# A fused two-layer transformer on one core: one weight product folded, index steps interleaved, two reads reshaped

**Trace summary.** The page is one execution under the profiler, slowest core; times in us unless marked ns, Lnnn a source line. Parts: engine busy times, 40 slices in busy tenths (PEclk is TensorE's granted clock), DMA queues, the critical chain, the costliest instruction groups (busy, mean ns, idle before and its releaser), DMA issues. The chain is left out here.

```text
span 549.0 us, 10865 instructions
## 1 busy us (share of the span) xinstructions
PE 471.2 (86%) x4169; PEld 359.1 (65%) x4169; DVE 365.0 (66%) x808; ACT 261.5 (48%) x583; POOL 254.4 (46%) x233
## 2 busy tenths in 40 slices
PE   2888879999899899998899789983899889599963
PEld 0576547888688678886676343572787766499952
DVE  2647657888578687885477744499688986734423
ACT  7247764434243244334367443173777755134430
POOL 5026543464444367776656200007777027236650
PEclk9989999999999999999999989995899999989985
DMA  4545748000000012222200000049311002699217
GB/s 154 206 168 210 285 151 227 0 1 2 0 0 1 1 39 62 67 63 72 65 4 3 1 0 1 1 133 391 107 31 29 5 12 106 209 295 280 84 61 229
DMA packets 24723, 51.53 MB, mean 94 GB/s; under 512 B 4264, under 2 KB 16705, under 8 KB 23520
## 3 DMA queue, kind: packets, MB, share of 16 engines
q1 hardware_dynamic: 18704, 40.62, 21.9%
q0 software_dynamic: 5968, 10.22, 6.1%
HBM read 43.99 MB, written 12.37 MB: 103 GB/s over the span
## 5 line engine op out<-in xcount | busy, mean ns | idle before, releaser
L755 PE MATMUL ps<-x_split,gate_up_split 128*128 128x512 f32 x384 | 96.3, 393 | 0.1
L755 PEld LDWEIGHTS ps<-x_split,gate_up_split 128*128 128x128 f32 x384 | 72.0, 188 | 17.1 <-issue 1.5
L2205 POOL DMA_INDIRECT wbig<-new_kv,prepi x40 | 43.4, 1084 | 68.4 <-DMA new_kv<-work 56.5
L946 POOL TENSOR_TENSOR gate_up_split<-wbig,gate_up_split 128x768 fp32r<-128x768 f32 (+1 forms) x24 | 41.5, 1732 | 52.4 <-ACT gate_up_split L884 52.3
L866 DVE TENSOR_TENSOR hidden_split<-work,hidden_split 128x512 fp32r<-128x512 f32 x34 | 37.8, 1112 | 23.1 <-ACT hidden_split L935 23.1
L2137 POOL DMA_INDIRECT chosen<-work,wbig x31 | 30.5, 984 | 31.8 <-ACT work L2116 16.7
L935 ACT ACTIVATE hidden_split<-work 128x512 fp32r<-128x512 f32 x34 | 21.4, 630 | 50.0 <-DVE work L861 50.0
L777 PE MATMUL ps<-hidden_split,down_split 128*128 128x512 f32 x160 | 42.5, 395 | 2.7 <-issue 1.4
L952 POOL TENSOR_TENSOR down_split<-wbig,down_split 128x384 fp32r<-128x384 f32 (+1 forms) x24 | 29.1, 1213 | 25.9 <-ACT down_split L891 25.8
L2205 POOL DMA_INDIRECT wbig<-in_cache_dram,prepi x32 | 33.5, 1047 | 7.6 <-issue 7.1
L777 PEld LDWEIGHTS ps<-hidden_split,down_split 128*128 128x128 f32 x160 | 29.8, 188 | 10.7 <-issue 4.3
(11 more groups left out here) (356 smaller groups left out, 1160.3 us busy)
## 6 DMA issues: line engine op xcount, KB each, us to landing
work<-in_wE_dram SPq DMA_DIRECT2D x1, 5376.0 KB, 19.6
wbig<-in_wF_dram SPq DMA_DIRECT2D x3, 1664.0 KB, 7.2
sorted<-wmid SPq DMA_DIRECT2D x1, 3999.0 KB, 17.3
wbig<-in_wG_dram SPq DMA_DIRECT2D x1, 3072.0 KB, 10.6
wbig<-in_wE_dram SPq DMA_DIRECT2D x6, 384.0 KB, 3.9
wbig<-chosen SPq DMA_DIRECT2D x8, 256.0 KB, 5.2
wbig<-sorted SPq DMA_DIRECT2D x1, 1935.0 KB, 12.9
wmid<-in_wE_dram SPq DMA_DIRECT2D x5, 384.0 KB, 5.8
```

The costliest lines, as they stand in the source:

```text
L755: mm = nc.tensor.matmul(o, self.gus[:, w % 2, a, 2 * m + k, :], self.xs[:, b, k, n * HALF:(n + 1) * HALF], start=(k == 0 and a == b), stop ...
L946: nc.gpsimd.tensor_tensor(self.gus[:, k % 2, 1, 0:self.gu_chunks], self.gate_up[:, :, j * P:(j + 1) * P], self.gus[:, k % 2, 0, 0:self.gu_ ...
L2205: return nc.gpsimd.indirect_dma_start(dst, None, table, bass.IndirectOffsetOnAxis(ap=rows.bitcast(U32), axis=0), **({} if bound is None el ...
```

**Starting point.**

| what | before |
|---|---|
| time, median of 3 | 550.5 us (550.47 to 551.21) |
| time of the profiled execution | 550.97 us |
| its span in the trace | 549.0 us |
| busy PE / DVE / ACT / POOL | 471.2 / 365.0 / 261.5 / 254.4 us |
| chain that ended last: PE / DVE / issue / DMA | 24% / 12% / 2% / 2% of the span |
| PE clock granted, 524 to 549 us | 0.67 of full speed |

**Reference program.**

```python
x = x + attn(mix(x))                                    # layer 0, first half
x = x + ffn(lora_ffn(x))                                # layer 0, second half
# layer 1: second attention, then retrieval from memory banks
o   = softmax(causal(q @ k.T * beta / 4)) @ v           # 16 heads of 16
y   = o @ Wo_cond.T                                     # output projection of the second attention
q   = y @ Wq_attn.T                                     # query projection of the retrieval
s   = elu(q) + 1
a   = (s @ memories[n]) / clip(s . memory_norms[n])     # 4 banks, combined by weights
x   = x + combined @ Wo_attn.T                          # y is used nowhere else
# layer 1: paged attention z, then a mixture of experts over z
z = paged_attention(x)
w, idx = top2(softmax(z @ Wr.T + bias))                 # 16 experts, 2 per token
x = x + sum_k w[k] * expert[idx[k]](z) + shared_expert(z)
```

**Change tried.** First, the output weights of the second attention and the query weights of the retrieval are multiplied into one matrix on TensorE (`fold_query`, after the keys of the second 256 tokens and before the first scores), VectorE copies the product over the old query weights, and `lin_query` reads attT. `out_rows` and the copies into yT are gone in the second attention. Second, `over_vector` becomes a generator of seven pieces, which the shared expert's VectorE code calls after each of its x_lo, hidden and h_lo operations. Third, the sorted rows come in by four transfers, of 1, 5, 10 and 15 tiles. Fourth, results are scattered to 2 * token + choice, so that a token's two rows are adjacent, and read back by four transfers in place of eight.

```diff
-    token = (np.arange(P)[:, None] + P * np.arange(2 * NT)[None, :]).astype(pad.dtype)
+    token = (2 * (np.arange(P)[:, None, None] + P * np.arange(NT)[None, None, :])
+             + np.arange(2)[None, :, None]).reshape(P, 2 * NT).astype(pad.dtype)
...
-    f["wB"] = np.concatenate([chunks(i["L1_cond_" + n].T) for n in ("Wq", "Wk", "Wv", "Wo")], axis=1)
+    f["wB"] = np.concatenate([chunks(i["L1_cond_" + n].T) for n in ("Wq", "Wk", "Wv")] + [chunks(i["L1_cond_Wo"])], axis=1)
...
                     keys(1)
+                    self.first_wait(pe)
                     pe.wait_ge(sem(self.in_ready[0]), self.in_ready[1] + 4)
...
                 weigh(4)
-                out_rows(0, 0)
                 if self.beside_tensor:
-                    out_rows(0, 1)
                     weigh(5)
                     self.beside_tensor(pe, 0)
                     weigh(6)
                     self.beside_tensor(pe, 1)
+                    weigh(7)
                 else:
...
-                keep_projection(0)
                 if self.beside_vector:
                     self.beside_vector(dve)
-                keep_projection(1)
+                else:
+                    keep_projection(0)
+                    keep_projection(1)
...
         def lin_query(pe, n, c):
             if n == 0 and c == 0:
-                pe.wait_ge(sem("ld_late"), 48)
-            pe.wait_ge(sem("att_out"), ATT_TOTAL["out"] + 2 * n + 2)
+                pe.wait_ge(sem("fold_kept"), 1)
+            pe.wait_ge(sem("att_o_kept"), ATT_TOTAL["o_kept"] + 4 * n + 4)
...
-                                      yT[:, k, n * HALF:(n + 1) * HALF], start=(k == 0), stop=(k == KC - 1))
+                                      attT[:, k, n * HALF:(n + 1) * HALF], start=(k == 0), stop=(k == KC - 1))
...
+        def fold_query(pe):
+
+            ffn_b.wait(pe, "h_ready", ffn_b.n_units)
+            for c in range(KC):
+                for k in range(KC):
+                    mm = nc.tensor.matmul(ps[:, FOLD_BANK, c * D:(c + 1) * D], att_b.wo[:, k, c * P:(c + 1) * P], lin_wq[:, k, :],
+                                          start=(k == 0), stop=(k == KC - 1))
+            mm.then_inc(sem("fold_done"), 1)
+
+        def keep_fold(dve):
+            dve.wait_ge(sem("fold_done"), 1)
+            nc.vector.tensor_copy(lin_wq.rearrange("p c o -> p (c o)"), ps[:, FOLD_BANK, :]).then_inc(sem("fold_kept"), 1)
...
                     nc.vector.tensor_tensor(hid[:, i % 3, :], ps[:, 5 + 2 * (i % 2), :], gated[:, i % 2, :],
                                             ALU.mult).then_inc(s("h_ready"), 1)
+                    self.between_vector()
...
+        PIECES = (slice(0, 1), slice(1, 6), slice(6, NE), slice(NE, N_TILE))
...
-            for n, t in enumerate((slice(0, 4), slice(4, NE), slice(NE, N_TILE))):
+            for n, t in enumerate(PIECES):
                 sp.dma_start(x_tile[:, t, :], sorted_d.rearrange("(t p) f -> p t f", p=P)[:, t, :]).then_inc(sem(f"x_read{n}"), 16)
...
             for q in range(4):
-                for c in range(2):
-                    sp.dma_start(chosen[:, 2 * q:2 * q + 2, c, :],
-                                 chosen_d.rearrange("(c g p) f -> c p g f", c=2, p=P)[c, :, 2 * q:2 * q + 2])\
-                        .then_inc(sem(f"chosen{q}"), 16)
+                sp.dma_start(chosen[:, 2 * q:2 * q + 2].rearrange("p g c f -> p g (c f)"),
+                             chosen_d.rearrange("(g p c) f -> p g (c f)", c=2, p=P)[:, 2 * q:2 * q + 2])\
+                    .then_inc(sem(f"chosen{q}"), 16)
...
             lin_coef(dve)
+            keep_fold(dve)
             att_b.vector(dve)
...
+            over = over_vector(dve)
+            moe.between_vector = lambda: next(over, None)
             moe.vector(dve)
-            over_vector(dve)
+            for _ in over:
+                pass
             experts_vector(dve)
```

More of the change, by code:

```diff
@@ L349, in __init__ @@
                 self.second_input = None
+                self.first_wait = None
                 self.beside_tensor = self.beside_vector = self.beside_scalar = None
@@ L467, in tensor @@
                     self.beside_tensor(pe, 1)
+                    weigh(7)
                 else:
+                    out_rows(0, 0)
                     weigh(5)
@@ L471, in tensor @@
                     weigh(6)
-                weigh(7)
-                out_rows(1, 0)
-                out_rows(1, 1)
+                    weigh(7)
+                    out_rows(1, 0)
+                    out_rows(1, 1)
             def vector(self, dve):
@@ L524, in keep_projection @@
                         to = self.out_to[:, c, n * HALF:(n + 1) * HALF]
[L525 to L532, removed]
+                        if c == 0 and n == 0:
+                            dve.wait_ge(sem("ld_x_feat"), 16)
+                        nc.vector.scalar_tensor_tensor(to, ps[:, 2 + c, :], const("bo")[:, c:c + 1], to,
+                                                       ALU.add, ALU.add).then_inc(s("out"), 1)
                 if self.biased:
@@ L695, in __init__ @@
                 self.split_ahead = split_ahead
+                self.between_vector = lambda: None
                 self.blocks = list(range(nj))
@@ L1138, in program @@
         sig = cut(work, 4096, 2048).rearrange("p (c t) -> p c t", c=KC)
-        sigq = [cut(t, a + i * HALF, HALF) for t, a in ((work, 0), (work, 19456), (work, 6144), (wbig, NGT * 256)) for i in range(4)]
+        sigq = [cut(t, a + i * HALF, HALF) for t, a in ((work, 2048), (work, 19456), (work, 6144), (wbig, NGT * 256)) for i in range(4)]
         sig4 = cut(work, 11264, NH // 2 * T).rearrange("p (i t) -> p i t", i=NH // 2)
@@ L1146, in program @@
         Q_BANK = ((4, 5), (6, 6))
+        FOLD_BANK = 7
         NORM_BANK = (0, 6)
@@ L1467, in page_tensor @@
             tr.then_inc(sem("fold_turned"), 1)
-            pe.wait_ge(sem("fold_kept"), 1)
+            pe.wait_ge(sem("fold_kept"), 2)
             for k in range(KC):
@@ L1549, in logits @@
                 mm.then_inc(sem("route_logit"), 1)
-            pe.wait_ge(sem("fold_kept"), 2)
+            pe.wait_ge(sem("fold_kept"), 3)
             keys(0)
@@ L1651, in page_scalar @@
             nc.scalar.activation(wo_turned.rearrange("p c k -> p (c k)"), ps[:, 4, :], ACT.Copy).then_inc(sem("fold_kept"), 1)
-            act.wait_ge(sem("fold_done"), 1)
+            act.wait_ge(sem("fold_done"), 2)
             nc.scalar.activation(page_wo[:, :, D:D + NE], ps[:, 5, 0:KC * NE].rearrange("p (k e) -> p k e", k=KC), ACT.Copy)\
@@ L2009, in over_vector @@
             link(nc.vector.scalar_tensor_tensor(upto[1], tiles[1], float(P), ahead[1], ALU.mult, ALU.add))
+            yield
             link(tt(over_oh, by_tile(ahead[0]), number, ALU.is_le))
+            yield
             for edge, sign in ((upto[0], ALU.subtract), (ahead[1], ALU.add), (upto[1], ALU.subtract)):
@@ L2026, in turn @@
             def turn(t):
-                pe.wait_ge(sem(f"x_read{0 if t < 4 else 1 if t < NE else 2}"), 16)
+                pe.wait_ge(sem(f"x_read{sum(t >= piece.start for piece in PIECES) - 1}"), 16)
                 if t >= 2:
@@ L2093, in experts_vector @@
                     g = slice(2 * q, 2 * q + 2)
-                    dve.wait_ge(sem(f"chosen{q}"), 32)
+                    dve.wait_ge(sem(f"chosen{q}"), 16)
                     nc.vector.tensor_tensor(chosen[:, g, 0], chosen[:, g, 0], chosen[:, g, 1], ALU.add).then_inc(sem("chosen_sum"), 1)
@@ L2159, in program @@
         att_a = Attention(xnT, 0, ("mix_out", 0), ("ld_wA", 16), True, xT)
-        att_b = Attention(xT, 2048, ("ffn_out", 4), ("ld_late", 48), False, yT)
+        att_b = Attention(xT, 2048, ("ffn_out", 4), ("ld_late", 48), False, None)
+        att_b.first_wait = fold_query
         att_b.beside_tensor = lambda pe, c: lin_query(pe, 0, c)
```

**Predicted.** The prediction took the change to act in three stages, each on the chain that ended last: second attention, start of the experts and tail. Sum: 550.5 - 1.4 (3.2 - 1.8) - 2.5 - 1.5 = 545.1 us, between 542.3 and 548.3 us.

**Outcome.** New time over old: 0.9834, so faster.

The kernel after takes 541.5 us (median of 4 runs, 541.05 to 544.1) where the kernel before takes 550.55 us (550.47 to 551.21). The ratio is 0.9834 with a 95% interval of 0.9802 to 0.9867, so 7.3 to 10.9 us less. The forecast was 545.1 us, between 542.3 and 548.3: the direction was right, and the gain was larger than the range allowed.

A forecast was written before the change was run, and what follows sets the result against it.

The forecast's parts named there:

- cost of the four extra products ahead of the first scores: Second attention: the fold puts 1.8 us of TensorE ahead of the first scores, starting the whole softmax that much later.
- end of the second attention: After the softmax: VectorE's tables, masks and sigma end the wait, about 3.2 us before TensorE was free in the kernel before.
- start of the experts: Expert start: overflow steps fit VectorE's idle gaps, second tile's arrival is the limit; first multiplication about 2.5 us sooner.
- read of the results at the end: Tail: four issues with rows twice as long start the last piece 2.0 us sooner, part lost; 1.5 us gain.
- The way to the other side: Ahead of the memory stage: TensorE idles some 6 us; lower clock could cost 6.5 us, giving 551.6 us; slower 0.05.

**Why the range was missed though the direction was right.**

The measured gain is 9.0 us (7.3 to 10.9). Its main cause is the weight product: with it alone the kernel took 545.1 us, 5.7 us less than before (3.0 to 8.5 by the interval), where the forecast gave it 1.4 us. Without it the three other parts gave 2.3 us (0.6 to 4.0). Term by term, in us, with the sizes that repeated in the profiles:

| term of the sum | forecast | measured |
|---|---|---|
| cost of the four extra products ahead of the first scores | +1.8 | -1.4 |
| end of the second attention | -3.2 | -4.1 |
| start of the experts | -2.5 | -2.4 |
| read of the results at the end | -1.5 | -0.6 |
| sum | -5.4 | -8.5 |

**The step that failed: "1.8 us of TensorE ahead of the first scores, for which VectorE already waits".** The forecast added the four products to the path in full and had the whole softmax start that much later. The size of the work was right (1.89 us), but not what it displaces. I read VectorE's 6.59 us of idle time ahead of its first softmax step as time in which TensorE was working, and charged the products to it. TensorE itself stood still in that time: 1.41 us in the first round of scores and 1.24 us in the second, in the middle of a run of small products, with "issue" as the reason. Nothing in the data was awaited. Both stops can be seen in the timeline of the kernel before. The four products alone, with nothing else changed, made the stretch from the first key product of the second attention to the last transposition of its softmax 42.07 us, against 43.46 us before, and VectorE's first step came 8.6 us after the first product, against 8.5. The time of that kernel does not tell it from the kernel before (ratio 0.9970, 0.9936 to 1.0004), so the term stands on the stretch, which was 42.06 to 42.08 us in all six profiles with the products ahead of the scores. Without the products the kernel after took 43.23 us for the stretch. Placed behind the first scores, they left the first gap of 1.41 us in place and the stretch was 43.94 us.

What the stops are: they lay after the same records (108 of 128, then 92 of 128) in the kernel before and in six variants without products ahead of the scores, and the first of them also with the products behind the first scores, fifteen stops in all. From one to the next it is 256 TensorE records: 128 products, 127 weight loads and a semaphore wait. The profile has a DMA queue "instruction" that moved 34 packets of 16,384 bytes in the kernel before, one for every 255 of TensorE's 8,660 records. Such a packet goes ahead of each of the fifteen stops. In the kernel before the first lasted from 265.58 to 266.90 us, with the scores beginning at 265.51 us and TensorE going on at 268.23 us. In all fifteen, TensorE went on 1.3 to 1.5 us after the packet had ended, whether the packet took 0.9 us or 1.4. The timing so ties each stop to a packet: TensorE waits for its own instructions, because a run of products of 12 ns each used up what it had before the next packet was usable. The Trainium skill says in "Runtime: NRT & Kernel Launch", section "Instruction fetch mechanics", that engines fetch instructions in blocks of 16 KiB, 256 instructions. The spacing of 256 records and the size of the packets agree with it. The same section says that the fetch is mostly hidden because the dispatch is slower than the fill; for runs of products this small the traces disagree, with 1.2 to 1.8 us at a time. That the packet is held up by the one large load nearby is ruled out: with that load moved behind all scores, the stops were 1.16 and 1.79 us at the same records.

Why the added products remove the stops is only in part shown. It is not that their 1.89 us give the packet time: in all six profiles with the products ahead of the scores, the packet had ended 2.6 to 3.3 us before the first of them began. It began 1.1 to 1.3 us after the first key product, against 5.4 to 5.6 us in the eight profiles with the first stop. What fits the times is that the request for a packet stands at a fixed place in the instruction stream. In those eight profiles the packet began 1.05 to 1.20 us after TensorE's semaphore wait ahead of the scores (264.53 us in the kernel before), so the request seems to stand just behind that wait; the sixteen added records (eight products, eight weight loads) push the wait behind the request. This is argued. No variant added sixteen instructions that take no time, which would tell the place of the request from the work.

**"VectorE finishes about 3.2 us before TensorE was free": right mechanism, size off.** The stretch from the softmax to the norm product was 12.15 us before and 8.01 us after, 4.1 us less. The forecast was that without its copies and the second half's output products, VectorE's own small operations would end the wait. I had added mean durations of these operations, and they overlap: eight tables of 0.29 us took 2.10 us. That explains 0.2 us; where the rest of the 0.9 us lies is open. That VectorE was the limit there is shown by the kernel after with VectorE's masks moved into the memory stage: 7.20 us, and then TensorE ended the wait.

**Start of the experts: right.** The forecast was 2.5 us, because the copy of the first tile waited for VectorE's overflow steps and not for its rows. With only the overflow steps spread the kernel ran 2.5 us faster (1.5 to 3.5), with only the smaller first piece not at all (ratio 1.0008), because VectorE's copy was awaited, not the rows. With both, the arrival of tile 1 is the limit, as forecast. The size did not repeat everywhere: the stretch became 19.7 to 19.9 us, from 22.2, in four profiles, but 21.0 us in the kernel with all parts but the weight product, where the row scatters began 0.7 us later.

**The end: forecast -1.5 us, measured -0.6.** The forecast took most of the time saved by half as many issues. Four reads took 8.5 us from the first issue to the last sum, eight took 9.1 (medians of eight and six profiles), and with this part alone the time could not be told from before (ratio 0.9991). The last piece did set out 2.0 us sooner, but the data were not in sooner by as much. In 3 us that began 1.5 to 2.1 us after the first issue, the DMA engines moved 301 GB/s in two kernels with eight reads and 345 to 371 in three with four, and they were busy 96% of the time or more. So the data were the limit, not the issues.

**The way to the other side did not come.** It was that TensorE, idle for longer ahead of the memory stage, would run its products there at the lower clock. TensorE did idle longer ahead of the memory stage (busy 1.72 of 4 us between 305 and 309 us), and the query product that had taken 3.52 us at a granted clock of 0.66 took 1.91 us. The lower clock came in other places, between 338 and 342 us (0.61) and between 442 and 445 us (0.56), where it cost 1.6 us ahead of the paged attention's output products. It also fell into the softmax in three of the eight profiles with a stop (45.1 to 45.5 us for that stretch, 43.2 to 44.0 in the others) and in none of the six without; whether the stops bring it on is not shown. In the code ahead of the second attention, which no variant changes, the profiles ran from 257.8 to 262.6 us. Two of the shortest (257.8 and 258.0 us) had a granted clock of 1.00 between 30 and 40 us, two of the longest (262.1 and 262.6 us) 0.83. So 1.4 us of the 10.1 between the two profiled spans lie in untouched code and are not the change's. The range was 6 us wide around a sum with a term of the wrong sign, and had no room for a scatter of this size.

**What to carry to other kernels.**

When an engine idles, ask what the engine that it waits for was doing, and look in that engine's own timeline for "issue" gaps before charging added work to the path. Behind such a gap, look at the DMA queue "instruction": a packet that ends 1.3 to 1.5 us before the engine goes on points to the engine's own instructions. Here 1.9 us of products ahead of a run of tiny products saved 1.4 us, with that packet some 4 us earlier, and the same products a few instructions later left the gap in place and the stage 0.5 us longer than before. Multiplying two weight matrices that follow each other removes not only products but the copy between them and the wait that sits at the end of a half; price it by what the other engines still have to do before the next stage. And where small gains are read from single profiles, cut them into stretches at the same instructions and compare several variants: the stretches here repeated to 0.02 us where code and clock were the same, while totals scatter by some us.

**What the runs showed of the hardware.**

- Runs of TensorE products of 32 x 32 x 64 (128 records in 1.48 us) stopped for 1.2 to 1.8 us with nothing awaited, at fixed places in the instruction stream, 256 records apart. TensorE went on 1.3 to 1.5 us after a 16,384-byte packet of the queue "instruction" had ended. Sixteen more records ahead of the wait in front of them, eight of them products, made the packet begin 1.1 to 1.3 us after the first key product instead of 5.4 to 5.6, and the stops were gone.
- The lower clock of TensorE falls in different places in executions of the same code: one query product of four records took 1.91 to 1.93 us or 2.97 to 3.71 us, and stretches of equal code differ by up to 4.8 us in 260.
- A first piece of one tile (129 KB) let its turn begin 2.2 to 2.8 us after the issue, one of two tiles 3.0 to 3.2 us, one of four tiles 3.8 to 3.9 us.
